# Reordering VectorE's products in the edge-gathering loop of a graph-network kernel

## The edit

The product `top` (L1312) moves to the next group's step list (lag 1), between the first compare and `dot2`; the four products of `vectors` and `raised` trade places so that each `raised` (one operand in PSUM) comes ahead of its `vectors` (both in SBUF). GpSimd's wait on `prod` is one higher, so that it covers the moved product.

```diff
             def gather(it, k):
                 s = TP * it + k
                 pool.wait_ge(pay_ld[k], 32 * it + 32)
-                free(pool, prod, 6 * (s + 1 - TP) - 1)
+                free(pool, prod, 6 * (s + 1 - TP))
                 free(pool, dot_rdy, s + 1 - TP)
...
-            ring_steps(dve, finish, middle, join, (dot1, 1), (sources(0), 0), (dot2, 1), (sources(1), 0), (dot3, 1), (factor, 0), (vectors(0), 0),
-                       (raised(0), 0), (top, 0), (vectors(1), 0), (raised(1), 0))
+            ring_steps(dve, finish, middle, join, (dot1, 1), (sources(0), 0), (top, 1), (dot2, 1), (sources(1), 0),
+                       (dot3, 1), (factor, 0), (raised(0), 0), (vectors(0), 0), (raised(1), 0), (vectors(1), 0))
```

## The program it belongs to

```python
es = ys[dst]
ev = yv[dst]
sh0 = edge_sh[:, :1]
sh1 = edge_sh[:, 1:]
m0a = wA * es * sh0
m0b = wD * jnp.einsum('eud,ed->eu', ev, sh1) * INV_SQRT3
m1a = wB[:, :, None] * es[:, :, None] * sh1[:, None, :]
m1b = wC[:, :, None] * ev * sh0[:, :, None]
mid_s = jnp.concatenate([m0a, m0b], axis=1)
mid_v = jnp.concatenate([m1a, m1b], axis=1)
ns = jax.ops.segment_sum(mid_s, src, num_segments=N)
nv = jax.ops.segment_sum(mid_v, src, num_segments=N)
```

## The kernel as it stood

| | before |
|---|---|
| time, median of 3 runs | 4848.25 us (4845.57 to 4848.5) |
| the profiled execution's own time | 4843.25 us |
| its span | 4841.4 us |
| TensorE / VectorE / ScalarE / GpSimd busy | 86% / 78% / 67% / 69% |
| GpSimd, the indirect gathers of the loop (L1275) | 1665.7 us busy, 541.2 us idle before them |
| VectorE, idle before L1308 | 277.4 us, mostly for the gathered rows |
| TensorE, idle before L1465 | 269.3 us, mostly for VectorE's L1357 |

### Its profile

How to read it: one execution, slowest core, us unless ns; L and a number is a source line. 1 busy time by engine, 2 the same in 40 slices (tenths; PEclk the granted TensorE clock), 3 DMA queues, 4 the chain that set the end, 5 groups by cost and what they waited for, 6 DMA issues and landing times. The chain is left out here.

```text
span 4841.4 us, 107094 instructions
## 1 busy us (share of the span) xinstructions
PE 4165.7 (86%) x16332; PEld 2294.3 (47%) x16333; DVE 3775.9 (78%) x9505; ACT 3255.1 (67%) x10357; POOL 3329.7 (69%) x3494
## 2 busy tenths in 40 slices
PE   4888989878888888858888888888888888888998
PEld 3676555566666666623333332233323233336566
DVE  8766666688888888858888888888888888878123
ACT  5455333368888888637887877777777777768222
POOL 4777777777777777767777777777777777752500
PEclk9999999999999999979999999999999999999999
DMA  4444444444444444347777777777777777753000
GB/s 135 134 156 157 151 149 149 148 139 138 137 136 135 137 138 137 127 139 218 221 222 218 223 220 219 220 220 228 227 226 226 225 224 224 223 168 99 31 17 27
DMA packets 525166, 807.21 MB, mean 167 GB/s; under 512 B 168839, under 2 KB 297991, under 8 KB 525068
## 3 DMA queue, kind: packets, MB, share of 16 engines
q0 software_dynamic: 159744, 441.38, 28.9%
q1 hardware_dynamic: 365324, 364.73, 25.7%
HBM read 530.89 MB, written 274.87 MB: 166 GB/s over the span
## 5 line engine op out<-in xcount | busy, mean ns | idle before, releaser
L1275 POOL DMA_INDIRECT region_c<-y_d,scratch x1712 | 1665.7, 973 | 541.2 <-issue 407.8
L536 POOL DMA_INDIRECT sorted_d<-scratch x1616 | 1562.3, 967 | 550.6 <-issue 496.2
L1465 PE MATMUL ring<-region_c,scratch 128*128 128x512 f32 x3424 | 1707.3, 621 | 269.3 <-DVE region_c L1357 267.3
L1042 PE MATMUL ring<-scratch 128*128 128x256 f32 x3232 | 884.1, 400 | 184.8 <-DVE scratch L627 100.2
L1465 PEld LDWEIGHTS ring<-region_c,scratch 128*128 128x128 f32 x3424 | 584.1, 190 | 901.4 <-issue 901.4
L1402 ACT ACTIVATE bank<-region_c,scratch 128x64 f32<-128x64 f32 x3424 | 958.8, 303 | 26.6 <-DMA region_c<-y_d,scratch 25.1
L1411 ACT ACTIVATE acc<-ring x857 | 508.3, 593 | 455.7 <-ACT acc L1411 219.1
L1042 PEld LDWEIGHTS ring<-scratch 128*128 128x128 f32 x3232 | 580.1, 193 | 438.0 <-DVE scratch L627 151.8
L1402 ACT ACTIVATE scratch<-region_c,scratch 128x64 f32<-128x64 f32 x1712 | 574.1, 335 | 0.0
L1320 DVE TENSOR_TENSOR region_c<-region_c,scratch 128x384 f32<-128x384 f32 x856 | 471.8, 551 | 0.0
L1334 DVE TENSOR_TENSOR region_c<-bank,scratch 128x384 f32<-128x384 f32 x856 | 470.5, 550 | 0.0
(11 more groups left out here) (307 smaller groups left out, 6362.9 us busy)
## 6 DMA issues: line engine op xcount, KB each, us to landing
scratch<-sorted_d SPq DMA_DIRECT2D x856, 262.0 KB
region_c<-y_d,scratch POOLq DMA_INDIRECT x1712
sorted_d<-scratch POOLq DMA_INDIRECT x1616
region_c<-conv_d SPq DMA_DIRECT2D x49, 384.0 KB
conv_d<-acc SPq DMA_DIRECT2D x72, 256.0 KB
scratch<-mix_d SPq DMA_DIRECT2D x98, 128.0 KB
mix_d<-scratch SPq DMA_DIRECT2D x98, 128.0 KB
scratch<-in_a_dram SPq DMA_DIRECT2D x101, 64.0 KB
```

The costliest lines, as they stand in the source:

```text
L536: pool.indirect_dma_start(e.sorted_d, bass.IndirectOffsetOnAxis(ap=idx[:, slot:slot + 1], axis=0), rows[:, slot], None).then_inc(put[slot] ...
L1042: mm = pe.matmul(bank_w[s][:, k * D:(k + 1) * D], h2T[h][:, q * P:(q + 1) * P], w3z[:, k], start=True, stop=True)
L1275: pool.indirect_dma_start(y[k][:, t], None, e.y_d, bass.IndirectOffsetOnAxis(ap=pay[k][:, t, DST:DST + 1].bitcast(U32), axis=0)).then_inc( ...
L1465: mm = pe.matmul(e.ring[:, bass.ds(now, 512)], hot[k][:, t], msg[k][:, t], start=False, stop=(t % 2 == 1), skip_group_check=True)
```

## Forecast, written ahead of the run

The prediction took GpSimd's indirect gathers to bound the loop. Removing their whole 39 us excess would end at 4809 us; it expected somewhat less, about 30 us, hence 4818 us, range 4800 to 4862.

## On the chip

Run time went up by 0.77%.

The new order takes 4883.55 us (median of 4 runs, 4878.05 to 4894.04) against 4847.87 us before (4845.57 to 4848.5): ratio 1.0077, 95% interval 1.0064 to 1.009. It is slower by 36 us. On another chip the same kernel took 4878.80 us against 4839.90, again 1.0077 (1.006 to 1.0094).

What follows compares the result with a forecast made beforehand.

Steps and rivals of the forecast that it cites:

- GpSimd's gathers set the pace, VectorE is off the path: Gathering loop: four gathers per group, 5.1 us, set the pace; VectorE idles 0.82 us before the product awaiting gathered rows.
- The step that a dependent product might add 0.1 us to VectorE's chain: VectorE, gathering loop: the factor product, now read by the very next instruction, may cost about 0.1 us of idle time.
- At most 39 us were to be had from gathers longer than 0.95 us: Loop's 1,712 gathers: mean exceeds 0.95 us by 23 ns, 39 us in all, all on the path; ends at 4809 us.
- the 30 us that it was to save: Whole kernel: expected saving, somewhat below the 39 us because a single product may still hold a gather; 4818 us.
- Only two such instructions back to back hold a gather: Gathering loop: GpSimd is held off while VectorE reads two SBUF operands back to back; the new order separates them with PSUM reads.
- two gathers that both started in L1320: Evidence for pairs: gathers starting 0.21 and 0.41 us into the two L1320 took 1.16 and 0.97 us, against 0.95 undisturbed.
- The rival that was named: Loop: any two-SBUF-operand product holds starting gathers; spread out, 0.1 us more per group, 428 times, about 4890 us; slower: chance 0.17.

## Looking back

### Why the prediction was wrong

Main cause: a gather that starts while a VectorE instruction reads two SBUF operands is held until about 0.13 us before that instruction's end, and in the new order more gathers start where much of such an instruction is left to run. 408 of 1,712 were held, before 242. The gathers became 37.1 us longer in all, and the loop 33.6 us, of the 36.9 us by which the span grew. With the same products reading one operand from PSUM, in the same order and nearly as long, the mean gather fell from 995 to 950 ns. The kernel took 4811.4 us, on a chip where the kernel before took 4840.3. The old order with the same edit took 4808.0, so that whatever else the new order has costs about 3 us at most.

- **GpSimd's gathers set the pace, VectorE is off the path.** Right. The step that a dependent product might add 0.1 us to VectorE's chain held as well: from L1308's start to the next instruction's it went from 0.34 to 0.47 us, and was taken out of the wait for gathered rows (277 to 255 us, in a loop 34 us longer).
- **At most 39 us were to be had from gathers longer than 0.95 us.** Right in size: with the products reading PSUM the old order's gathers lost 40.0 us of busy time, and the kernel went from 4840.3 to 4808.0 us on one chip, 32 us. But the new order doesn't bring them: the 30 us that it was to save became 36 us more.
- **Only two such instructions back to back hold a gather.** This is the step that failed. It was read from two gathers that both started in L1320, and in the kernel before every L1320 stands behind L1308 or L1312, so those two rows couldn't tell a pair from a single instruction. In the new order a lone L1312 holds a gather by 0.20 us and a lone L1320 by up to 0.39. And the trace of before, had more of its gathers been looked at, would have shown it: of the gathers that started in L1308 with more than 0.17 us of it left, 29 were let go near its end, although L1320 followed at once, and only 13 were held through both.
- **The rival that was named** (any such product holds a gather, and spread out they meet more starts, 4890 us) is what happened, at 4883.6 us, and it deserved the larger chance. That its number was so close is in part luck. It saw L1308 and L1312 meeting more starts, and they cost 12.6 and 0.4 us before and 9.7 and 6.2 after, only 3 us more; the 28.6 us of the second L1320 it didn't foresee.

Why the old order loses less: a gather starts every 1.25 us when nothing holds it. In the old order the second L1320 starts 1.27 us behind the first. A gather held by the first is let go just before that one's end, and the next starts 1.25 us on, just before the end of the second, where there is next to nothing left to wait for: in the kernel before, a gather that started 0.21 us into the first L1320 took 1.16 us, and the next, 0.41 us into the second L1320, 0.97. Over the loop the second L1320 cost 2.6 us. In the new order the product that stood between them (L1312) is gone and the distance is 0.93 us. Now the second L1320 meets gathers whose predecessor started ahead of the first one, or at its very start, and went free: that is so for all 161 of them, where before 146 of 162 followed a held one. The second L1320 costs 31.2 us: 28.6 more of the 37. The first L1320 adds 2.6, L1312 by itself in the next group's place 5.8 (0.4 to 6.2) and the two scalar-tensor-tensor instructions of the loop's side work (L1363, L1380) 2.4; L1308 gives back 2.9. With a compare put between them, for a distance of 1.32 us, the second L1320 cost 12.1 us against 32.2 beside it, and the kernel took 4868.6 us against 4878.8.

How far each order would miss wasn't worked out well even afterwards. A sketch with the measured lengths and arrival times gave 2192 us for the old loop (measured 2195), but 2247 for the new one (2228), 2211 for L1312 moved alone (2222) and 2202 for L1320 and L1334 exchanged alone (2211). Only the ranking of the four came out. That the rows of a group arrive by when its gathers went out, and so by the holds before, is a likely reason; it was not tested.

### What to carry to other kernels

Where GpSimd's gathers set the pace, look at what VectorE runs at each gather's start: every instruction with two SBUF operands is a stretch in which a start waits, single or not. Fewer or shorter such stretches help. With an operand in PSUM the kernel took 0.7% less here; it multiplied by other values there, so this is what the holds are worth and not yet a kernel to use. Shuffling them only changes which starts they meet, and an order that has been tuned may owe its time to a distance between two of them that equals the gathers' rhythm. Before a rule about pairs is read from a trace, look for rows where the single instruction does it alone, and for rows where the pair doesn't do it.

### What was not expected of the hardware

- The two block each other unequally. A gather is held for up to the rest of a product, a product only when a gather starts between 0.02 us ahead of its start and 0.04 us behind it, and then by at most 0.07 us. In the kernel after, 97 products with two SBUF operands lasted over 0.015 us longer than usual, and all were such; with one operand in PSUM none did. One of them, an L1320 of 0.62 us in place of 0.55, and the gather that started 0.03 us into it and kept its 0.95:

```profile
2547.28 0.62 DVE L1320 TENSOR_TENSOR region_c<-region_c,scratch 128x384 f32<-128x384 f32 x1
```

```profile
2547.31 0.95 POOL L1275 DMA_INDIRECT region_c<-y_d,scratch  x1 [0.30 <-issue]
```

A product that starts later under a running gather is not held up: over the loop L1320 took 549 ns on the mean after and 551 before, though in both loops most of them run under a gather. The Trainium skill, "SBUF — State Buffer", section "SBUF: two separate sides", says that of a VectorE instruction with two SBUF inputs and a GpSimd instruction that reads SBUF whichever starts first gets the shared ports for the whole instruction, and the other fully blocks. That the first to start goes first agrees with this trace. But the gather blocks a product for 0.07 us at most and not for its 0.95, and a product lets a gather go 0.13 us before its own end.
- What counts is a gather's start. One that starts in L1334 and runs on under a whole L1320 takes its 0.95 us, as the one at 3517.77 us in the kernel after.
- Scalar-tensor-tensor instructions with two SBUF tensors hold gathers as well: L1363 and L1380 account for all that was left, 4.2 us, when the products read PSUM, and one gather was held there for 0.25 us.
